# Values matmuls in two column halves, and the stacks of queries and keys loaded from two queues

## The chip, the cores and the metric

The kernel runs on one core of a Trainium2 chip. The metric is the device time of one execution in microseconds, the median of several runs. All rows shown come from one profiled execution.

## The reference

One transformer block on `x` of shape 4 x 1024 x 256: attention with 16 heads of 16 dimensions and rotary position embedding, a layer norm, a mixture of 16 experts with two chosen per token and a shared expert, and a second layer norm. The change touches only the attention:

```python
qkv = (x @ w_qkv).reshape(Bc, Lc, 3, H, HD)
q, k, v = (qkv[:, :, 0], qkv[:, :, 1], qkv[:, :, 2])
q = rope(jnp.transpose(q, (0, 2, 1, 3)), Lc)
k = rope(jnp.transpose(k, (0, 2, 1, 3)), Lc)
v = jnp.transpose(v, (0, 2, 1, 3))
att = jnp.einsum('bhqd,bhkd->bhqk', q, k) * scale
att = jax.nn.softmax(att, axis=-1)
out = jnp.einsum('bhqk,bhkd->bhqd', att, v)
```

## The kernel before, in words

The attention works in 16 units, each of one batch and four heads (`HG = 4`). A unit has 16 steps (`STEPS`): eight key tiles of 128 keys for each of two halves of 512 queries. The loop of every engine runs over t, the number of the step over all units (256 steps), with a lead of 11 steps ahead of it.

In a step TensorE issues, for each of the four heads n, one **score** matmul (`score`, L279: 128 keys by 512 queries) into one of three PSUM banks (`RING = 3`), and beside it one **maxima** matmul (`maxima`, L293) for a step 11 steps later. Score and maxima of one turn use different rows of the array; the text calls the two a pair. ScalarE takes the exponential of each score bank into `probs` (L409) and so frees the bank. A score waits until the bank of three before it is free. VectorE reduces every two maxima matmuls to a negated row maximum (L458), from two PSUM groups of 1024 columns (`GROUP_RING = 2`).

After its four pairs TensorE issues the **values** matmuls of the step before (`values`, L311): v times probs, accumulated in `acc_ps` over the eight key tiles of a half. They wait until the fourth exponential of the step before is done (`bank_freed` of `at["score", t, HG - 1]`), and with a new accumulation until ScalarE has copied the old one out (`acc_copied`, L416). `values` already works on two halves of 256 columns, one call for each; each call is four heads, and the trace shows two records for each head's matmul. Behind the values, in some steps, stand extras: projections of q and k for the unit after the next (L322; steps 2, 3, 4 and 6 of a unit, none in the last two units), of v (L329), a transpose of the maxima (L336) and, once in eight steps (`turned_at`), four transposes of the copied accumulator (L343).

The scores are taken in higher precision: each rotated value is split into a high part `part0` and a low part `part1` (by VectorE for the first unit, by GpSimd in `rope` for the others). For each head the **stack** of keys `k_st` holds the rows high, low, high and that of queries `q_st` the rows high, high, low (16 rows each), so that one matmul over 48 rows sums three products. Two more rows carry the maxima. SyncE loads these stacks: `load_stacks(w)` issues 24 transfers for unit w, 64 KB each, 12 of keys and 12 of queries in turn, after the split of the unit (`lo_done`) and after the last score of the unit two before (`bank_filled`), whose buffers it fills again. The first maxima of unit w, in the sixth step of unit w - 1, wait for all 24 (`stack_loaded`). GpSimd waits for the same signal before it writes the parts of the unit after.

SyncE's queue also holds, in this order around a load: the swaps of neighbouring rows for the rotation (`swap`, L213) and the placing of the maxima into `q_st` (`place_negmax`, L237). GpSimd's holds `rope` and the clearing of rows in HBM (`clear_rows`, L523).

Of the kernel before, what the change touches and what calls it, by code (L numbers as in the profile page):

```python
# [6 lines left out]
P = 128  # L7
# [5 lines left out]
HG = 4  # L13
# [13 lines left out]
PARTS = 2  # L27
SLOTS = 3
Q_SLOT = [0, 0, 1]
K_SLOT = [0, 1, 0]  # L30
ROWS = SLOTS * HD
# [89 lines left out]
def attention(nc, x_t, w_units, cos_t, sin_t, eye, attn, rows_dram, spare_ids):  # L121
# [6 lines left out]
    with ExitStack() as ctx:  # L128
# [22 lines left out]
        roped = sb("roped", [P, HALF])  # L151
        part = [sb(f"part{n}", [P, L]) for n in range(PARTS)]
        v_sb = [sb(f"v_sb{p}", [P, KT, HEADS, VW]) for p in range(2)]
# [36 lines left out]
        lo_done = sem("lo_done")  # L190
        stack_loaded = sem("stack_loaded")
        negmax_hi = sem("negmax_hi")
# [7 lines left out]

        STACK = 2 * SLOTS * HG * 16
        PLACED = 2 * M_ROWS * 16

        @block.sync
        def _(sp):
# [8 lines left out]

            def load_stacks(w):
                if w == 0:
                    sp.wait_ge(first_split, 2)
                    sp.wait_ge(stacks_set, 2)
                else:
                    sp.wait_ge(lo_done, w * 2)  # L220
                if w >= 2:
                    sp.wait_ge(bank_filled, at["score", (w - 1) * STEPS - 1, HG - 1] + 1)
                for j in range(HG):
                    band, pair = j // 2, j % 2
                    for slot in range(SLOTS):
                        to = band * BAND + slot * HD
                        sp.dma_start(k_st[w % 2][to:to + HD, pair, :],
                                     part[K_SLOT[slot]][(HG + j) * HD:(HG + j + 1) * HD, :]).then_inc(stack_loaded, 16)
                        sp.dma_start(q_st[w % 2][to:to + HD, :, pair, :],
                                     part[Q_SLOT[slot]][j * HD:(j + 1) * HD, :].rearrange("d (a t) -> d a t", a=2)).then_inc(stack_loaded, 16)  # L230

# [14 lines left out]
            sp.dma_start(ids[:, :], spare_ids).then_inc(ids_loaded, 16)  # L246
            load_stacks(0)
            for h in range(2):
                swap(1, h)
            place_negmax(0, 0)  # L250
            for u in range(UNITS):
                w = u + 2
                if u + 1 < UNITS:
                    load_stacks(u + 1)
                if w < UNITS:
                    swap(w, 0)
                place_negmax(u, 1)
                if w < UNITS:
                    swap(w, 1)
                    if w % GROUPS == GROUPS - 1 and w + 1 < UNITS:  # L260
                        sp.wait_ge(bank_filled, at["qk", w, 3] + 1)
                        load_x((w + 1) // GROUPS)
                if u + 1 < UNITS:
                    place_negmax(u + 1, 0)

        @block.tensor
        def _(pe):
# [16 lines left out]
            def maxima(r, i, kh):  # L284
                w, m = r // STEPS, r % STEPS
                if m == 0 and i == 0 and kh == 0:
                    pe.wait_ge(stack_loaded, (w + 1) * STACK)
                n = at["group", r, i]
# [61 lines left out]
            for t in range(-LEAD, ALL_STEPS + 2):  # L350
                scoring, r = 0 <= t < ALL_STEPS, t + LEAD
                if scoring:
                    for i in range(2):
                        for kh in range(2):
                            score(t, 2 * i + kh)
                            if r < ALL_STEPS:
                                maxima(r, i, kh)
                    if t >= 1:
                        for i in range(2):
                            values(t - 1, i)  # L360
                else:
                    if r < ALL_STEPS:
                        for kh in range(2):
                            for i in range(2):
                                maxima(r, i, kh)
                    if t == ALL_STEPS:
                        for i in range(2):
                            values(t - 1, i)
# [65 lines left out]
        def _(dve):  # L434
            swap_mask = [lane ^ 1 for lane in range(32)]

            def first_rope(h):
# [10 lines left out]
                dve.wait_ge(first_roped, h + 1)  # L448
                nc.vector.tensor_copy(part[0][:, cols].bitcast(F32R), probs[1][:, h, :]).then_inc(first_step, 1)
                dve.wait_ge(first_step, 3 * h + 3)  # L450
                nc.vector.tensor_tensor(part[1][:, cols].bitcast(F32R), probs[1][:, h, :], part[0][:, cols], ALU.subtract)\
                    .then_inc(first_split, 1)
# [47 lines left out]
        def _(pool):  # L500
            def rope(w, h):
# [8 lines left out]
                pool.wait_ge(roped_done, k + 1)  # L510
                pool.wait_ge(stack_loaded, w * STACK)
                nc.gpsimd.tensor_copy(part[0][:, cols].bitcast(F32R), roped[:, :]).then_inc(hi_done, 1)
                pool.wait_ge(hi_done, k + 1)
                nc.gpsimd.tensor_tensor(part[1][:, cols].bitcast(F32R), roped[:, :], part[0][:, cols], ALU.subtract).then_inc(lo_done, 1)

# [9 lines left out]
            for p in range(2):  # L525
                nc.gpsimd.memset(v_sb[p][:, :, :, :], 0.0).then_inc(v_cleared, 1)
            pool.wait_ge(v_cleared, 2)
            for p in range(2):
# [6 lines left out]
            for h in range(2):  # L535
                rope(1, h)
            for u in range(UNITS):
                if u + 2 < UNITS:
                    for h in range(2):
# [846 lines left out]
```

## Time and profile before

| what | value |
|---|---|
| median of the 3 runs shown | 1318.07 us (1316.71 to 1323.45) |
| time of the profiled execution | 1312.18 us |
| its span, first to last instruction | 1310.3 us |
| TensorE busy | 1065.0 us, 81% |
| VectorE busy | 860.9 us, 66% |
| ScalarE busy | 700.6 us, 53% |
| GpSimd busy | 382.3 us, 29% |
| mean granted TensorE clock | 0.912 of full |

The busy times are unions of instructions, and a matmul that is in flight counts as busy though the next could overlap it; so 81% is no measure of how much room is left. The attention ends near 867 us; the rest of the span is the output projection, the routing, the experts and their sum, which the change leaves as they are.

### The profile page before, as it was taken

To read this page: it belongs to the slowest core of one execution; us is meant where nothing else is said; L and a number is where in the kernel's file an instruction comes from. 1 tells how busy PE (TensorE), PEld (TensorE's weight loads), DVE (VectorE), ACT (ScalarE), POOL (GpSimd) and SP (SyncE) were. 2 spreads that over 40 slices of the span, in tenths; PEclk is the share of its full clock that TensorE was granted. 3 is DMA by queue.
4 is the path that set the end of the run, shared out by engine and by line. 5 is a ranking of instruction groups with operands and counts; after the bars stand their busy time and mean duration, and the time that the engine had idled before them with its cause. 6 is when DMAs were issued, how large, how long until landed. Compare 5 with 4: busy or idle time off the path is not lost. (4 is left out here: it accounts for less than half of the span.)

```text
span 1310.3 us, 23367 instructions
## 1 busy us (share of the span) xinstructions
PE 1065.0 (81%) x8081; PEld 620.8 (47%) x8083; DVE 860.9 (66%) x1294; ACT 700.6 (53%) x1467; POOL 382.3 (29%) x406
## 2 busy tenths in 40 slices
PE   1789999999999999999999998969717749999400
PEld 1444444444444444444444444438706537777300
DVE  3678878678787778787778796507473214445287
ACT  0157777677777777777777776743202213333113
POOL 3321321312311303303303210003107744556343
PEclk7889999999999999999999998989758869999755
DMA  4132231231331321430321340014397864444297
GB/s 127 29 62 57 88 66 44 64 58 47 101 59 37 79 49 42 102 71 30 66 56 52 66 103 9 3 43 129 107 295 240 261 199 133 141 148 154 94 353 245
DMA packets 99868, 134.59 MB, mean 103 GB/s; under 512 B 13760, under 2 KB 78656, under 8 KB 99776
## 3 DMA queue, kind: packets, MB, share of 16 engines
q1 hardware_dynamic: 86336, 99.71, 29.9%
q0 software_dynamic: 9216, 29.44, 6.0%
q10 hardware_dynamic: 4224, 4.19, 0.9%
q8 instruction: 59, 0.97, 0.3%
q14 instruction: 33, 0.27, 0.1%
HBM read 57.73 MB, written 42.02 MB: 76 GB/s over the span
## 5 line engine op out<-in xcount | busy, mean ns | idle before, releaser
L458 DVE TENSOR_REDUCE negmax<-maxima_ps 128x1 f32<-128x1024 f32 x512 | 602.8, 1219 | 173.7 <-PE maxima_ps L293 173.2
L409 ACT ACTIVATE probs<-scores_ps 128x512 f32<-128x512 f32 x1024 | 530.3, 603 | 105.1 <-PE scores_ps L279 100.8
L293 PE MATMUL maxima_ps<-k_st,q_st 48*128 48x512 f32 x1024 | 392.0, 471 | 35.8 <-DMA q_st<-part 30.1
L279 PE MATMUL scores_ps<-q_st,k_st 50*128 50x512 f32 x1024 | 382.0, 454 | 32.0 <-ACT probs L409 21.4
L311 PE MATMUL acc_ps<-probs,v_sb 128*32 128x256 f32 x4096 | 276.6, 388 | 0.0
L279 PEld LDWEIGHTS scores_ps<-q_st,k_st 50*128 50x128 f32 x1024 | 170.8, 186 | 215.7 <-ACT probs L409 137.2
L293 PEld LDWEIGHTS maxima_ps<-k_st,q_st 48*128 48x128 f32 x1024 | 168.1, 188 | 66.1 <-issue 25.4
L505 POOL TENSOR_TENSOR term_c<-raw,cos_sb 128x512 f32<-128x512 f32 x30 | 38.2, 1274 | 483.9 <-ACT raw L387 483.9
L311 PEld LDWEIGHTS acc_ps<-probs,v_sb 128*32 128x32 f32 x4096 | 107.3, 109 | 109.2 <-ACT probs L409 50.2
L1091 PE MATMUL gate_up_ps<-weights,rows_t 128*128 x448 | 125.1, 404 | 4.1 <-issue 2.7
L1123 ACT ACTIVATE gate<-gate_up_ps 128x128 f32<-128x128 f32 x112 | 31.1, 278 | 127.7 <-PE gate_up_ps L1091 127.7
L1044 POOL DMA_INDIRECT out_dram<-result,result_row x80 | 77.2, 965 | 71.2 <-ACT result L1137 33.4
L1155 DVE TENSOR_TENSOR hidden<-gate_up_ps,gate 128x128 f32<-128x128 f32 x112 | 32.6, 291 | 98.0 <-ACT gate L1123 96.5
L1091 PEld LDWEIGHTS gate_up_ps<-weights,rows_t 128*128 128x128 f32 x448 | 82.0, 204 | 14.0 <-issue 6.6
L1082 PE MATMUL rows_t_ps<-idn,rows 128*128 128x128 f32 x224 | 46.2, 290 | 48.0 <-DMA rows<-rows_dram 47.6
L387 ACT COPY raw<-scores_ps 128x256 f32<-128x256 f32 x64 | 23.9, 373 | 109.9 <-PE scores_ps L322 109.9
L322 PE MATMUL scores_ps<-xt_sb,w_sb 128*128 128x256 f32 x256 | 74.9, 419 | 8.3 <-DMA w_sb<-in_w_units 8.3
L1149 DVE COPY rows_t<-rows_t_ps 128x256 f32<-128x256 f32 x112 | 47.4, 424 | 48.5 <-PE rows_t_ps L1082 47.7
L1108 PE MATMUL down_ps<-weights,hidden_t 128*128 x224 | 71.8, 404 | 5.5 <-issue 3.5
L1029 POOL DMA_INDIRECT rows_dram<-to_scatter,slot_q x64 | 61.7, 964 | 32.6 <-issue 20.2
L1137 ACT COPY result<-down_ps 128x256 f32<-128x256 f32 x112 | 41.7, 372 | 53.6 <-PE down_ps L1108 42.9
L322 PEld LDWEIGHTS scores_ps<-xt_sb,w_sb 128*128 128x128 f32 x256 | 45.7, 197 | 37.2 <-ACT probs L409 21.8
(116 smaller groups left out, 832.6 us busy)
## 6 DMA issues: line engine op xcount, KB each, us to landing
k_st<-part SPq DMA_DIRECT2D x192, 64.0 KB, 2.3
q_st<-part SPq DMA_DIRECT2D x192, 64.0 KB, 2.4
rows_dram<-blank POOLq DMA_DIRECT2D x16, 642.5 KB, 3.7
rows<-rows_dram SPq DMA_DIRECT2D x20, 514.0 KB, 3.7
to_scatter<-rows_dram SPq DMA_DIRECT2D x16, 512.0 KB, 5.8
routed<-out_dram SPq DMA_DIRECT2D x16, 512.0 KB, 9.4
swapped<-raw SPq DMA_DIRECT2D x60, 128.0 KB, 2.0
xt_sb<-in_x_t SPq DMA_DIRECT2D x4, 1024.0 KB, 5.2
```

The lines of the kernel that those rows point to most:

```text
L279: nc.tensor.matmul(out[:, :], k_st[w % 2][base:base + ROWS + M_ROWS, n % 2, s % KT * P:(s % KT + 1) * P].bitcast(F32R), q_st[w % 2][base:b ...
L293: mm = nc.tensor.matmul(maxima_ps[n % GROUP_RING][:, kh * HALF:(kh + 1) * HALF], q_st[w % 2][base:base + ROWS, qt // 4, j % 2, qt % 4 * P: ...
L311: last = nc.tensor.matmul(acc_ps[j * VW:(j + 1) * VW, cols], v_sb[b % 2][:, kt, g * HG + j, :], probs[t % PROBS][:, j, cols], start=(kt == ...
L322: last = nc.tensor.matmul(out[:, 0:CHUNK], w_sb[:, k, w % GROUPS, 0:2 * HG * HD], xt_sb[:, k, c * CHUNK:(c + 1) * CHUNK], start=(k == 0), ...
L409: nc.scalar.activation(probs[t % PROBS][:, n, :], scores_ps[at["score", t, n] % RING][:, :], ACT.Exp, scale=SCALE).then_inc(bank_freed, 1)
L458: nc.vector.tensor_reduce(negmax[m // KT][:, group_head(m, i), m // 2 % 4:m // 2 % 4 + 1], maxima_ps[n % GROUP_RING][:, :], AX.X, ALU.max, ...
L1029: nc.gpsimd.indirect_dma_start(rows_dram, bass.IndirectOffsetOnAxis(slot_q[par][:, k, t:t + 1], 0), to_scatter[par][:, k, t, :], None).the ...
L1044: nc.gpsimd.indirect_dma_start(out_dram, bass.IndirectOffsetOnAxis(result_row[par][:, t:t + 1], 0), result[par][:, t, :], None).then_inc(d ...
L1082: last = nc.tensor.transpose(rows_t_ps[k % 2][:, c * P:(c + 1) * P], rows[q][:, k % QUAD, c * P:(c + 1) * P], idn[:, :])
L1091: last = nc.tensor.matmul(gate_up_ps[n][:, 0:2 * F], rows_t[n][:, c * P:(c + 1) * P], weights[:, bass.ds(at + c * 2 * F, 2 * F)], start=(c ...
L1108: nc.tensor.matmul(down_ps[n][:, 0:D], hidden_t[n][:, :], weights[:, bass.ds(at + 4 * F, D)], start=True, stop=True).then_inc(down_done, 1)
L1149: nc.vector.tensor_copy(rows_t[k % 2][:, :], rows_t_ps[k % 2][:, 0:D]).then_inc(rows_copied, 1)
```

## The change

The two parts of the split become one tile `part` of shape 128 x 2 x 1024. The rows of the stacks stand in another order: high and low of each dimension in turn, and then the third 16. For keys, one transfer of 128 KB then takes high and low of a head together and a second one of 64 KB the high part again: 8 transfers, from SyncE. For queries there are 12 of 64 KB as before, now issued by GpSimd in `load_q_stack`, the first two into every second row. `load_q_stack(0)` stands behind GpSimd's first memsets, and `load_q_stack(u + 1)` ahead of the rotation of unit u + 2. The single semaphore becomes two, `k_loaded` and `q_loaded`, and TensorE and GpSimd wait for both. In TensorE's loop the two calls of `values` move: the first half stands after the second pair, the second after the fourth.

```diff
-        part = [sb(f"part{n}", [P, L]) for n in range(PARTS)]
+        part = sb("part", [P, PARTS, L])
...
-            def load_stacks(w):
+            def load_k_stack(w):
...
                 for j in range(HG):
-                    band, pair = j // 2, j % 2
-                    for slot in range(SLOTS):
-                        to = band * BAND + slot * HD
-                        sp.dma_start(k_st[w % 2][to:to + HD, pair, :],
-                                     part[K_SLOT[slot]][(HG + j) * HD:(HG + j + 1) * HD, :]).then_inc(stack_loaded, 16)
-                        sp.dma_start(q_st[w % 2][to:to + HD, :, pair, :],
-                                     part[Q_SLOT[slot]][j * HD:(j + 1) * HD, :].rearrange("d (a t) -> d a t", a=2)).then_inc(stack_loaded, 16)
+                    to, pair = j // 2 * BAND, j % 2
+                    rows = slice((HG + j) * HD, (HG + j + 1) * HD)
+                    sp.dma_start(k_st[w % 2][to:to + 2 * HD, pair, :], part[rows, :, :]).then_inc(k_loaded, 16)
+                    sp.dma_start(k_st[w % 2][to + 2 * HD:to + 3 * HD, pair, :], part[rows, 0, :]).then_inc(k_loaded, 16)
...
                 if m == 0 and i == 0 and kh == 0:
-                    pe.wait_ge(stack_loaded, (w + 1) * STACK)
+                    pe.wait_ge(k_loaded, (w + 1) * K_STACK)
+                    pe.wait_ge(q_loaded, (w + 1) * Q_STACK)
...
                             score(t, 2 * i + kh)
                             if r < ALL_STEPS:
                                 maxima(r, i, kh)
-                    if t >= 1:
-                        for i in range(2):
+                        if t >= 1:
                             values(t - 1, i)
...
+            def load_q_stack(w):
+                if w == 0:
+                    pool.wait_ge(first_split, 2)
+                else:
+                    pool.wait_ge(lo_done, w * 2)
+                if w >= 2:
+                    pool.wait_ge(bank_filled, at["score", (w - 1) * STEPS - 1, HG - 1] + 1)
+                for j in range(HG):
+                    to, pair = j // 2 * BAND, j % 2
+                    for n, stack_rows in enumerate((slice(to, to + 2 * HD, 2), slice(to + 1, to + 2 * HD, 2), slice(to + 2 * HD, to + 3 * HD))):
+                        pool.dma_start(q_st[w % 2][stack_rows, :, pair, :],
+                                       part[j * HD:(j + 1) * HD, n // 2, :].rearrange("d (a t) -> d a t", a=2)).then_inc(q_loaded, 16)
...
             for u in range(UNITS):
+                if u + 1 < UNITS:
+                    load_q_stack(u + 1)
                 if u + 2 < UNITS:
                     for h in range(2):
                         rope(u + 2, h)
```

On TensorE, an ordinary step of the kernel before, from the values of one step to those of the next:

```order
L311 MATMUL acc_ps<-probs,v_sb 32x256 x8
L279 MATMUL scores_ps<-q_st,k_st 128x512
L293 MATMUL maxima_ps<-k_st,q_st 128x512
L279 MATMUL scores_ps<-q_st,k_st 128x512
L293 MATMUL maxima_ps<-k_st,q_st 128x512
L279 MATMUL scores_ps<-q_st,k_st 128x512
L293 MATMUL maxima_ps<-k_st,q_st 128x512
L279 MATMUL scores_ps<-q_st,k_st 128x512
L293 MATMUL maxima_ps<-k_st,q_st 128x512
L311 MATMUL acc_ps<-probs,v_sb 32x256 x8
```

The same engine in the changed kernel, from the second half of one step's values to that of the next:

```order
L309 MATMUL acc_ps<-probs,v_sb 32x256 x4
L276 MATMUL scores_ps<-q_st,k_st 128x512
L291 MATMUL maxima_ps<-k_st,q_st 128x512
L276 MATMUL scores_ps<-q_st,k_st 128x512
L291 MATMUL maxima_ps<-k_st,q_st 128x512
L309 MATMUL acc_ps<-probs,v_sb 32x256 x4
L276 MATMUL scores_ps<-q_st,k_st 128x512
L291 MATMUL maxima_ps<-k_st,q_st 128x512
L276 MATMUL scores_ps<-q_st,k_st 128x512
L291 MATMUL maxima_ps<-k_st,q_st 128x512
L309 MATMUL acc_ps<-probs,v_sb 32x256 x4
```

The four pairs are the same; the eight values matmuls stand in two groups of four, and the sequence passes from pairs to values and back twice in a step instead of once.

On GpSimd at the start of the changed kernel (`v_sb` and `blank` are cleared by memsets, the last row is the first of a rotation):

```order
L537 MEMSET v_sb 128x4096 x2
L524 DMA q_st<-part 16x2x512 x12
L541 MEMSET v_sb 128x128 x2
L543 MEMSET blank 128x1285 x2
L502 ISA
L502 TENSOR_TENSOR term_c<-raw,cos_sb 128x512
```

The twelve transfers are new on this queue; the two pairs of memsets and the rotation now stand behind them.

## Rows read from the trace of the kernel before

**Rows 1.** The line of the scores: duration ns min/median/max, first and last start.

```profile
L279 PE MATMUL scores_ps<-q_st,k_st x1024: 385/491/794, 70.6 to 865.2; 50*128 50x512 f32 x171
```

**Rows 2.** Timeline, one step: start us, length us, engine, line, operation, count [idle before].

```profile
118.06 0.49 PE L279 MATMUL scores_ps<-q_st,k_st 50*128 50x512 f32 x1
...
118.40 0.39 PE L279 MATMUL scores_ps<-q_st,k_st 50*128 50x512 f32 x1
...
118.59 2.06 ACT L409 ACTIVATE probs<-scores_ps 128x512 f32<-128x512 f32 x4 [0.54 <-PE scores_ps L279]
118.64 0.39 PE L279 MATMUL scores_ps<-q_st,k_st 50*128 50x512 f32 x1
...
118.86 2.36 DVE L458 TENSOR_REDUCE negmax<-maxima_ps 128x1 f32<-128x1024 f32 x2 [0.25 <-PE maxima_ps L293]
119.24 0.49 PE L279 MATMUL scores_ps<-q_st,k_st 50*128 50x512 f32 x1
...
119.67 1.07 PE L311 MATMUL acc_ps<-probs,v_sb 128*32 128x256 f32 x16
...
120.67 0.49 PE L279 MATMUL scores_ps<-q_st,k_st 50*128 50x512 f32 x1
```

**Rows 3.** Waits of TensorE from 70 to 868 us: us in total, times, longest.

```profile
PE scores_ps L279 <- ACT probs L409: 21.4, 105, 0.5
PE maxima_ps L293 <- DMA q_st<-part: 6.2, 6, 4.0
```

**Rows 4.** Timeline of TensorE in the lead: two pairs of maxima, then a projection.

```profile
45.69 0.73 PE L293 MATMUL maxima_ps<-k_st,q_st 48*128 48x512 f32 x4
46.36 0.48 PE L322 MATMUL scores_ps<-xt_sb,w_sb 128*128 128x256 f32 x1
```

**Rows 5.** Timeline, the last quarter of the same step's values.

```profile
120.34 0.40 PE L311 MATMUL acc_ps<-probs,v_sb 128*32 128x256 f32 x4
```

**Rows 6.** Timeline around the copy of the accumulator and its transposes.

```profile
123.41 0.59 ACT L416 COPY acc_sb<-acc_ps 128x512 f32<-128x512 f32 x1
...
125.98 0.66 PE L343 MATMUL maxima_ps<-eye_f,acc_sb 128*128 128x128 f32 x4
...
126.56 0.50 PE L279 MATMUL scores_ps<-q_st,k_st 50*128 50x512 f32 x1
```

**Rows 7.** Timeline of the first unit's stacks.

```profile
19.79 0.65 SPq L227 DMA_DIRECT2D k_st<-part  x1
...
37.35 1.22 PE L293 MATMUL maxima_ps<-k_st,q_st 48*128 48x512 f32 x4 [23.85 <-DMA q_st<-part]
```

**Rows 8.** Transfers by tile: queue, count, KB each, median us to landing.

```profile
q_st<-part SPq DMA_DIRECT2D x192, 64.0 KB, 2.4
rows_dram<-blank POOLq DMA_DIRECT2D x16, 642.5 KB, 3.7
```

**Rows 9.** Groups by line: busy us, mean ns of one, idle us before.

```profile
L1044 POOL DMA_INDIRECT out_dram<-result,result_row x80 | 77.2, 965 | 71.2 <-ACT result L1137 33.4 <-issue 30.9 <-DMA out_dram<-result,result_row 3.6
...
L523 POOL DMA_DIRECT2D rows_dram<-blank x16 | 9.5, 592 | 4.8 <-POOL blank L521 4.8
```

**Rows 10.** Timeline of GpSimd, one of eight indirect transfers in a row.

```profile
1008.04 0.96 POOL L1029 DMA_INDIRECT rows_dram<-to_scatter,slot_q  x1 [0.30 <-issue]
```

**Rows 11.** Windows: us, busy PE, PEld, DVE, ACT, POOL, clock, DMA share, GB/s.

```profile
119.80:137.40 17.60, 17.04 (x152) 8.72 (x148) 14.10 (x16) 12.42 (x25) 1.27 (x1) 1.00 0.53 88
...
789.60:799.80 10.20, 9.67 (x54) 4.47 (x54) 4.75 (x5) 4.52 (x10) 0.00 (x0) 0.50 0.01 2
```

**Rows 12.** Timeline of unit 14's load and of TensorE's wait for it.

```profile
771.01 0.59 SPq L227 DMA_DIRECT2D k_st<-part  x1
...
785.64 0.50 PE L279 MATMUL scores_ps<-q_st,k_st 50*128 50x512 f32 x1
790.13 0.79 PE L293 MATMUL maxima_ps<-k_st,q_st 48*128 48x512 f32 x1 [3.99 <-DMA q_st<-part]
...
798.47 0.79 PE L279 MATMUL scores_ps<-q_st,k_st 50*128 50x512 f32 x1
```

More of the change, by code:

```diff
@@ L28 @@
 SLOTS = 3
-Q_SLOT = [0, 0, 1]
-K_SLOT = [0, 1, 0]
 ROWS = SLOTS * HD
@@ L190, in attention @@
         lo_done = sem("lo_done")
-        stack_loaded = sem("stack_loaded")
+        k_loaded = sem("k_loaded")
+        q_loaded = sem("q_loaded")
         negmax_hi = sem("negmax_hi")
@@ L199, in attention @@
         block = ctx.enter_context(nc.Block())
-        STACK = 2 * SLOTS * HG * 16
+        K_STACK = 2 * HG * 16
+        Q_STACK = 3 * HG * 16
         PLACED = 2 * M_ROWS * 16
@@ L246, in _ @@
             sp.dma_start(ids[:, :], spare_ids).then_inc(ids_loaded, 16)
-            load_stacks(0)
+            load_k_stack(0)
             for h in range(2):
@@ L253, in _ @@
                 if u + 1 < UNITS:
-                    load_stacks(u + 1)
+                    load_k_stack(u + 1)
                 if w < UNITS:
@@ L448, in first_rope @@
                 dve.wait_ge(first_roped, h + 1)
-                nc.vector.tensor_copy(part[0][:, cols].bitcast(F32R), probs[1][:, h, :]).then_inc(first_step, 1)
+                nc.vector.tensor_copy(part[:, 0, cols].bitcast(F32R), probs[1][:, h, :]).then_inc(first_step, 1)
                 dve.wait_ge(first_step, 3 * h + 3)
-                nc.vector.tensor_tensor(part[1][:, cols].bitcast(F32R), probs[1][:, h, :], part[0][:, cols], ALU.subtract)\
+                nc.vector.tensor_tensor(part[:, 1, cols].bitcast(F32R), probs[1][:, h, :], part[:, 0, cols], ALU.subtract)\
                     .then_inc(first_split, 1)
@@ L510, in rope @@
                 pool.wait_ge(roped_done, k + 1)
-                pool.wait_ge(stack_loaded, w * STACK)
-                nc.gpsimd.tensor_copy(part[0][:, cols].bitcast(F32R), roped[:, :]).then_inc(hi_done, 1)
+                pool.wait_ge(k_loaded, w * K_STACK)
+                pool.wait_ge(q_loaded, w * Q_STACK)
+                nc.gpsimd.tensor_copy(part[:, 0, cols].bitcast(F32R), roped[:, :]).then_inc(hi_done, 1)
                 pool.wait_ge(hi_done, k + 1)
-                nc.gpsimd.tensor_tensor(part[1][:, cols].bitcast(F32R), roped[:, :], part[0][:, cols], ALU.subtract).then_inc(lo_done, 1)
+                nc.gpsimd.tensor_tensor(part[:, 1, cols].bitcast(F32R), roped[:, :], part[:, 0, cols], ALU.subtract).then_inc(lo_done, 1)
+            def load_q_stack(w):
[10 more added lines that the diff above has]
+                                       part[j * HD:(j + 1) * HD, n // 2, :].rearrange("d (a t) -> d a t", a=2)).then_inc(q_loaded, 16)
             routed_rows = rows_dram[T:, :].rearrange("(n p r) c -> n p (r c)", p=P, r=BLANK)
@@ L526, in _ @@
                 nc.gpsimd.memset(v_sb[p][:, :, :, :], 0.0).then_inc(v_cleared, 1)
+            load_q_stack(0)
             pool.wait_ge(v_cleared, 2)
```

## The prediction

> **What bounds the kernel now.** The view of the scores' line says where the time is: its 1024 matmuls, four in each of 256 steps, stand between 70.6 and 865.2 us [rows 1], and what follows that loop is not edited. In the loop the timeline of one step gives the limit. The step begins with the first score matmul at 118.06 and the next begins at 120.67, so it takes 2.61 us [rows 2]. In those 2.61 us ScalarE works 2.06 us (four exponentials from 118.59) and then idles 0.54; VectorE works 2.36 us (two maxima from 118.86) and idles 0.25. Neither is full. TensorE starts its pairs (a score and a maxima matmul that run side by side) at 118.06, 118.40, 118.64 and 119.24, and its values matmuls at 119.67. The third and fourth pair stand 0.60 apart where the second and third stand 0.24 apart. So some 0.36 us of each step is a wait: the fourth score needs the bank that the step's first exponential frees, and that exponential could only start 0.53 us after the first score. Behind it come 1.00 us of values, in which ScalarE gets nothing new. The step is therefore a ring: first score, first exponential, fourth score, all values, next first score; no engine is its bound by busy time. The table of waits has the same: scores on ScalarE's probs 105 times, maxima on the stacks' transfers 6 times, 6.2 us in all, one of them 4.0 us [rows 3].
>
> **The split of the values.** The number of matmuls is the same; only their order on TensorE changes. Half the values now stands after the second pair, half after the fourth. It removes the 0.36 us, since the fourth score now comes long after the first exponential. It adds one more passage from pairs to values and back. I price a half step from rows:
>
> - first pair to second pair, after a return from values: 118.06 to 118.40, 0.34 us [rows 2].
> - second pair to the first value. In the loop of before a pair passes to values in 0.43 us (119.24 to 119.67 [rows 2]), but there the pair had waited, and its weights were loaded late. The nearest row of a pair that did not wait is in the lead: two pairs and the passage to a projection take 45.69 to 46.36, 0.67 us [rows 4], of which the first pair is 0.34, so 0.33 remain. I take 0.33, since the second pair of each half step will not wait either; 0.43 is the other bound, and nothing below the 0.24 of two adjoining pairs can be had.
> - half the values with the return to the pairs. The last quarter starts at 120.34 [rows 5], 0.67 after the first, so a quarter is 0.22, and the return takes 0.33 - 0.22 = 0.11 more. Half the values: 2 x 0.22 + 0.11 = 0.56 (rounded up with the first quarter's weights).
>
> Sum: 0.34 + 0.33 + 0.56 = 1.23 us, and 2.46 us for a step, 0.15 less than 2.61. The steps with a projection or a transpose add their own matmuls to both orders alike.
>
> Does anything else wait at 2.46? Counted from the step's first score: the second half's first score starts at 1.23, the third exponential 0.53 later at 1.76, the fourth some 0.5 later at 2.26 (four in 2.06 us), done near 2.86. The next step's first values need it at 2.46 + 0.67 = 3.13: 0.27 us to spare. The fourth score (1.57) needs the first exponential, which before let it start 1.18 us after the first score. VectorE's 2.36 us fit into 2.46 with 0.1 to spare, and the two groups of maxima now come half a step apart. So the ordinary step is TensorE's own.
>
> One kind of step is not ordinary. After every eighth step ScalarE copies the accumulator (0.59 us) behind its fourth exponential, and the first values of the following step wait for that copy; that same step ends with four transposes [rows 6]. Before, the values stood at the end of the step, over a microsecond behind the copy (123.41 to 124.00). Now the copy starts at 2.26 + 0.50, ends at 3.35, and is needed at 3.13: TensorE waits some 0.27 us with the signal. Then the step's second maxima come at 1.57 + 0.27 = 1.84, their reduction starts 0.46 later (118.40 to 118.86 [rows 2]) and ends 1.2 later at 3.5, while TensorE is through the transposes (0.58 us, 125.98 to 126.56) at 2.46 + 0.27 + 0.58 = 3.31: the next step's first maxima wait for the bank to about 3.6. Ordinary step and this one: 2.46 + 3.60 = 6.06, against 120.67 to 126.56 = 5.89 before; 0.17 lost, 31 times.
>
> Loop: 194 ordinary steps x 0.15 = 29.1 less, 31 x 0.17 = 5.3 more: **23.8 us less**. With 0.13 to 0.17 as the reading error of the step, 20 to 28.
>
> **The stacks.** Before, 24 transfers are issued by SyncE one behind another. At the start the first is issued at 19.79 and TensorE starts its maxima at 37.35, after a wait of 23.85 [rows 7]: 17.55 us, or 0.65 us for an issue and 2.4 us for the last one to land [rows 8]. After, SyncE issues 8 (5.2 us) and GpSimd 12 beside them, so GpSimd sets the end. Its price for so small a plain transfer is in no row. Bounds: 0.59 us, its own instruction for a larger plain transfer [rows 9]; above, 0.96 + 0.30 = 1.26 us, an indirect one with the gap ahead of it [rows 10]. I take 0.59 + 0.30 = 0.89, the plain form's duration with that gap. The twelfth is then issued after 11 x 0.89 = 9.8 us; it lands 2.4 to 3.7 us later [rows 8], and I take 12.5 us for the whole stack. The transfer engines themselves need 0.53 of 17.6 us = 9.3 us for the 24 [rows 11], so 12.5 is not below what they can do. Bounds: 9.3 and 17.6 us.
>
> Start: 17.55 - 12.5 = **5 us less** (0 to 8). GpSimd's memsets move behind the issues, but its next work waits for TensorE's projections anyway; SyncE's next work too.
>
> In the loop, the load of the next unit's stacks starts at the last score of a unit and is needed in the sixth step of the next. With the projections of most units the time is enough but for a few tenths: 6.2 - 4.0 = 2.2 us in five waits [rows 3]. Unit 14 has no projections, so its steps are short: issue at 771.01, needed at 785.64, there at 790.13 [rows 12], a window of 14.6 us. This wait let the clock fall: 789.6 to 799.8 ran at 0.50, that is 1.2 instead of 2.4 GHz [rows 11]. Two steps took 785.64 to 798.47, 12.83 us, where two ordinary ones take 5.22; I take 7.3 as lost (one of them has a transpose of its own). In the new order the window is some 0.4 us shorter, 14.2, and the stack stands after 12.5: no wait, no fall. **9.5 us less** (bounds: at 17.6 us the wait of unit 14 stays, and others get some tenths).
>
> GpSimd's queue: behind the 12 issues stand the next unit's rotation and the clearing of rows. The rotation waits for projections that end with that unit's fourth step, four steps (9.8 us and the projections) after the issues begin; hidden, and the rotated parts are needed only a unit later. SyncE's queue gets 16 x 0.65 = 10 us shorter, and the swaps behind it start no later.
>
> Sum: 23.8 + 5 + 9.5 = 38.3 us. The profiled execution took 1312.2 us, so 1273.9; it lies 5.9 us below the median of the runs, 1318.1, and on that scale the forecast is **1280 us**.
>
> **The rivals.**
>
> *The passage costs 0.43 wherever it stands.* Each passage of the loop's listing from pairs to values reads 0.43 [rows 2]; only the lead speaks for 0.33. Then a half step is 0.34 + 0.43 + 0.56 = 1.33, a step 2.66: 194 x 0.05 = 10 more, the 31 special ones about 0.28 x 31 = 9 more; with the stacks' 14.5 less that is about 1322 us, no change. From 0.37 on the split itself gains nothing.
> The page TensorEngine Tiling (Array Packing) of the Trainium skill, under Key Properties, says that a change of the tiling mode, not of the tile alone, drains TensorE, and the split doubles these changes. The rows agree that each change costs something (the 0.11 of the return); by the rule, if the drain is the whole 0.43, the time is this rival's 1322, by the lead's row it is 1280.
>
> *A wait remains.* VectorE has only 0.1 us to spare, the exponentials 0.27. If the step settles midway, at 2.53, the loop gives 194 x 0.08 - 5.3 = 10 us, and the time is about 1293.
>
> *GpSimd issues at 1.26.* The stack stands after 11 x 1.26 + 3.7 = 17.6 us: the load does not get faster. The start gains nothing, unit 14 still waits 3.4 us with a fall of the clock, the others 0.3 each: about 1297.
>
> *GpSimd is the new late one: slower.* Its 80 indirect transfers of the later stage take (77.2 + 71.2) / 80 = 1.86 us each with the idle time before them [rows 9]. At that price the stack stands after 24.2 us, 13 units wait some 7 us each (needed after about 17.3) and the time is near 1394. It decides from 1.40 us an issue: there 11 x 1.40 + 3.7 = 19.1 us, and 13 x 1.8 of waits with unit 14 and the start eat the rest. Against it: waits of its own stand in that 1.86, and the plain form is 0.59.
>
> **How the numbers follow.** Forecast 0.56 (1272 to 1292 by its own bounds), a wait remains 0.12, GpSimd at 1.26 0.12, passage at 0.43 0.11, GpSimd late 0.09. Half a per cent, about what runs of this kernel can tell apart, is 6.6 us: faster 0.56 + 0.12 + 0.12 = 0.80, same 0.11, slower 0.09. The range takes in the first three and a little below the forecast's own for a better start: 1265 to 1308; it leaves 0.20 out, all above.
>
> **What would show it.** In an ordinary step of the new trace: first scores 2.46 us apart, the passage from second pair to values 0.33, no wait of scores on probs; the accumulator's copy as the releaser of values once in eight steps, those steps near 3.6. Stack issues of GpSimd near 0.9 us apart; TensorE's first maxima near 32.3 us; no wait of maxima for a stack in unit 14 and the clock at 1.00 there. Wrong it is if the passage reads 0.43, if GpSimd's issues stand over 1.2 us apart, or if values wait for the fourth exponential in ordinary steps.

## The result, and the profile of the changed kernel

The changed kernel takes 1278.47 us (median of 4 runs, 1276.87 to 1282.53), beside it the kernel before 1319.72 us (4 runs, 1316.71 to 1323.45): a ratio of 0.969, with an interval of 0.965 to 0.973. In microseconds that is 41 less, by the interval 36 to 46; the sum had said 38.3. The profiled execution of the changed kernel took 1282.53 us, the longest of its four.

The ordinary step, as [rows 2] and [rows 5] of before. Timeline of TensorE in the changed kernel (start us, length us, engine, line, operation, count, idle before):

```profile
119.30 0.49 PE L276 MATMUL scores_ps<-q_st,k_st 50*128 50x512 f32 x1
...
119.64 0.39 PE L276 MATMUL scores_ps<-q_st,k_st 50*128 50x512 f32 x1
...
119.97 0.64 PE L309 MATMUL acc_ps<-probs,v_sb 128*32 128x256 f32 x8
...
120.53 0.49 PE L276 MATMUL scores_ps<-q_st,k_st 50*128 50x512 f32 x1
...
120.87 0.39 PE L276 MATMUL scores_ps<-q_st,k_st 50*128 50x512 f32 x1
...
121.19 0.64 PE L309 MATMUL acc_ps<-probs,v_sb 128*32 128x256 f32 x8
...
121.76 0.49 PE L276 MATMUL scores_ps<-q_st,k_st 50*128 50x512 f32 x1
...
122.77 0.64 PE L309 MATMUL acc_ps<-probs,v_sb 128*32 128x256 f32 x8 [0.28 <-ACT acc_sb L413]
...
124.58 0.66 PE L341 MATMUL maxima_ps<-eye_f,acc_sb 128*128 128x128 f32 x4
...
125.16 0.49 PE L276 MATMUL scores_ps<-q_st,k_st 50*128 50x512 f32 x1
...
125.43 0.50 PE L291 MATMUL maxima_ps<-k_st,q_st 48*128 48x512 f32 x1
```

From 119.30 to 121.76 the step takes 2.46 us, against 2.61. Its parts: first to second pair 0.34, second pair to values 0.33, half the values with the return 0.56, and the same again in the second half (0.34, 0.32, 0.57). The lower rows are the special step, as [rows 6]: the values wait 0.28 us for the accumulator's copy, and after the transposes the maxima start 0.27 us behind their score (125.16, 125.43), because VectorE's bank is still taken (its reduction ends at 125.38).

The waits of TensorE in the changed kernel, from 31 us to 880 us (total us, times, longest us), as [rows 3]:

```profile
PE maxima_ps L291 <- DMA k_st<-part: 18.6, 1, 18.6
PE acc_ps L309 <- ACT acc_sb L413: 8.6, 31, 0.3
```

The scores' wait on the exponentials (105 times before) is gone. The stacks are waited for once, at the start, and no longer in the loop.

The start, as [rows 7]. Timeline of the changed kernel; below it, for a unit with projections and for unit 14 (as [rows 12]), the last score before a load and the first maxima that need it:

```profile
19.59 0.73 SPq L226 DMA_DIRECT2D k_st<-part  x1
19.87 6.25 POOL L524 DMA_DIRECT2D q_st<-part  x12 [12.17 <-DVE part L448]
...
25.46 1.31 SPq L227 DMA_DIRECT2D k_st<-part  x1
...
31.90 1.22 PE L291 MATMUL maxima_ps<-k_st,q_st 48*128 48x512 f32 x4 [18.60 <-DMA k_st<-part]
...
410.66 0.39 PE L276 MATMUL scores_ps<-q_st,k_st 50*128 50x512 f32 x1
...
428.25 0.49 PE L291 MATMUL maxima_ps<-k_st,q_st 48*128 48x512 f32 x1
...
749.29 0.39 PE L276 MATMUL scores_ps<-q_st,k_st 50*128 50x512 f32 x1
...
763.70 0.49 PE L291 MATMUL maxima_ps<-k_st,q_st 48*128 48x512 f32 x1
```

The first stack stands 12.3 us after its first issue (19.59 to 31.90), against 17.55. GpSimd has issued its twelve transfers by 26.1, SyncE its eight by 26.8, and the last of them is there 5 us later. In a unit with projections the first maxima that need the new stack come 17.59 us after the last score that releases its buffers (410.66 to 428.25), in unit 14 they come 14.4 us after it, and neither waits. The clock and the transfer engines in the changed kernel (windows: us, busy PE, PEld, DVE, ACT, POOL, clock, DMA share, GB/s), as [rows 11]:

```profile
19.60:31.90 12.30, 0.00 (x0) 0.03 (x1) 0.00 (x0) 0.00 (x0) 8.96 (x16) 0.50 0.76 128
...
52.10:82.80 30.70, 28.00 (x97) 13.32 (x96) 20.16 (x19) 8.39 (x18) 7.39 (x14) 0.50 0.35 52
...
770.00:800.00 30.00, 29.20 (x277) 11.47 (x273) 28.27 (x29) 25.12 (x49) 0.00 (x0) 1.00 0.01 2
```

The stretch in which before had fallen to 0.50 after unit 14's wait is at full clock. The transfer engines work 0.76 of the time of the first load; before, it was 0.53 to 0.54 of a load. Transfers of the changed kernel (queue, count, KB each, median us to landing), as [rows 8]:

```profile
q_st<-part POOLq DMA_DIRECT2D x192, 64.0 KB, 4.5
...
k_st<-part SPq DMA_DIRECT2D x64, 128.0 KB, 5.2
```

And the group of GpSimd's issues, as [rows 9] (busy us, mean ns of one, idle us before):

```profile
L524 POOL DMA_DIRECT2D q_st<-part x192 | 96.4, 511 | 242.2 <-PE scores_ps L276 229.8 <-DVE part L448 12.2 <-POOL part L512 0.3
```

### The profile page after: what moved, and what is told of

Same layout as the page of the kernel before. It is cut to its first block and busy times, and to the rows that moved or that the text cites. A ratio compares the mean times of both kernels' runs of the same rounds, so it can differ in the third digit from the quotient of the medians.

```text
span 1280.6 us, 23318 instructions
## 1 busy us (share of the span) xinstructions
PE 1070.3 (84%) x8082; PEld 561.4 (44%) x8083; DVE 889.9 (69%) x1294; ACT 722.8 (56%) x1467; POOL 480.0 (37%) x598
## 5 line engine op out<-in xcount | busy, mean ns | idle before, releaser
L455 DVE TENSOR_REDUCE negmax<-maxima_ps 128x1 f32<-128x1024 f32 x512 | 623.5, 1223 | 120.8 <-PE maxima_ps L291 116.7
L406 ACT ACTIVATE probs<-scores_ps 128x512 f32<-128x512 f32 x1024 | 557.2, 597 | 102.1 <-PE scores_ps L276 59.1
L291 PE MATMUL maxima_ps<-k_st,q_st 48*128 48x512 f32 x1024 | 375.9, 456 | 22.0 <-DMA k_st<-part 18.6
L276 PE MATMUL scores_ps<-q_st,k_st 50*128 50x512 f32 x1024 | 377.4, 448 | 0.3 <-DMA q_st<-negmax_t 0.2
L309 PE MATMUL acc_ps<-probs,v_sb 128*32 128x256 f32 x4096 | 328.7, 393 | 9.0 <-ACT acc_sb L413 8.6
L276 PEld LDWEIGHTS scores_ps<-q_st,k_st 50*128 50x128 f32 x1024 | 156.7, 186 | 189.1 <-ACT probs L406 147.3
L524 POOL DMA_DIRECT2D q_st<-part x192 | 96.4, 511 | 242.2 <-PE scores_ps L276 229.8
L291 PEld LDWEIGHTS maxima_ps<-k_st,q_st 48*128 48x128 f32 x1024 | 154.3, 190 | 33.3 <-issue 21.6
L309 PEld LDWEIGHTS acc_ps<-probs,v_sb 128*32 128x32 f32 x4096 | 81.7, 108 | 196.1 <-issue 105.9
L502 POOL TENSOR_TENSOR term_c<-raw,cos_sb 128x512 f32<-128x512 f32 x30 | 38.3, 1277 | 169.5 <-ACT raw L384 169.5
```

What stands on the lines that cost most here:

```text
L276: nc.tensor.matmul(out[:, :], k_st[w % 2][base:base + ROWS + M_ROWS, n % 2, s % KT * P:(s % KT + 1) * P].bitcast(F32R), q_st[w % 2][base:b ...
L291: mm = nc.tensor.matmul(maxima_ps[n % GROUP_RING][:, kh * HALF:(kh + 1) * HALF], q_st[w % 2][base:base + ROWS, qt // 4, j % 2, qt % 4 * P: ...
L309: last = nc.tensor.matmul(acc_ps[j * VW:(j + 1) * VW, cols], v_sb[b % 2][:, kt, g * HG + j, :], probs[t % PROBS][:, j, cols], start=(kt == ...
L406: nc.scalar.activation(probs[t % PROBS][:, n, :], scores_ps[at["score", t, n] % RING][:, :], ACT.Exp, scale=SCALE).then_inc(bank_freed, 1)
L455: nc.vector.tensor_reduce(negmax[m // KT][:, group_head(m, i), m // 2 % 4:m // 2 % 4 + 1], maxima_ps[n % GROUP_RING][:, :], AX.X, ALU.max, ...
L524: pool.dma_start(q_st[w % 2][stack_rows, :, pair, :], part[j * HD:(j + 1) * HD, n // 2, :].rearrange("d (a t) -> d a t", a=2)).then_inc(q_ ...
```

## Experiments

The first four kernels ran beside the kernel before at 1310.81 us (9 runs), the other four on another chip beside it at 1314.95 us (9 runs). Three of them (all values in the middle, quarters, half the bytes) have a single run. The theory: the split is worth 0.15 us a step, the stacks are worth the start and unit 14, and the two add up.

### The split alone

```diff
+                        if t >= 1:
+                            values(t - 1, i)
-                    if t >= 1:
-                        for i in range(2):
-                            values(t - 1, i)
```

(made in the kernel before, with its 24 transfers from SyncE)

> The kernel before with the values split in two halves alone; the 24 transfers stay on SyncE. Theory (the split breaks the ring of score, exponential, fourth score and values): ordinary step 2.46 us instead of 2.61, steps with a new accumulation a little longer, so some 24 us less, of which unit 14 gives about 1 back because its window for the stacks gets shorter: about 1296 us, with the wait for the stack at the start (23.85 us) and in unit 14 (4 to 5 us) as before. Rival (most of the 41 us came from the stacks): 1310 us or more.

It takes 1315.18 us (six runs; 1312.39 without the longest of them, 1330.53), a ratio of 1.003 (0.999 to 1.008): no gain at all, and the theory missed. The step itself is 2.46 us here as well. Waits of TensorE in this kernel from 60 to 880 us:

```profile
PE maxima_ps L293 <- DMA q_st<-part: 13.6, 14, 4.1
```

Two places of its timeline, the last score before a load and the first maxima that need it:

```profile
418.47 0.39 PE L279 MATMUL scores_ps<-q_st,k_st 50*128 50x512 f32 x1
...
438.30 0.50 PE L293 MATMUL maxima_ps<-k_st,q_st 48*128 48x512 f32 x1 [1.74 <-DMA q_st<-part]
```

Two windows of it:

```profile
638.80:649.00 10.20, 10.20 (x53) 3.75 (x51) 4.85 (x5) 4.96 (x10) 4.96 (x5) 0.50 0.04 14
789.00:809.40 20.40, 19.59 (x108) 6.47 (x108) 10.41 (x9) 10.12 (x19) 0.00 (x0) 0.50 0.01 2
```

The table of waits has the stacks late in 14 places instead of 6, and after two of the waits the clock falls, after unit 14's for 20.4 us instead of 10.2. Not every wait is followed by a fall: behind the 1.74 us at 438.30 the clock stays at 1.00, so what makes it fall is not shown. In the order of the split, work without a wait leaves 17.59 us between release and need (410.66 to 428.25 above). The load of 24 takes 18.4 to 19.8 us from release to use here (418.47 to 438.30 is 19.83), so it is 0.8 to 2.2 us late in the units with projections, and in unit 14, whose steps are shorter, TensorE waits 4.1 us. In the order of before that stretch was some 18.4 us, since the last score of a step stood 1.43 us ahead of its end (119.24 and 120.67 in [rows 2]) and now 0.9 (120.87 and 121.76), and since the five steps behind it took 16.9 us and now take 16.7. The stacks alone, next, have the order of before and no wait for a stack, and there the stretch is 18.36 us (415.74 to 434.09). So the split took 0.77 us from the work that covers the load.

The load was too long for its cover before the split too, by more than the six places say. In the kernel before, the first maxima of all 14 units from unit 2 on start 0.04 us behind the landing of the stack's last transfer, 18.4 to 19.7 us after the release. One of them, whose release is at 368.36:

```profile
387.85 0.49 PE L293 MATMUL maxima_ps<-k_st,q_st 48*128 48x512 f32 x1 [0.62 <-DMA q_st<-part]
```

An estimate of where the split's gain went, from the lengths of the units in the two profiles (first score to the first of the next unit): some 10 us (0.77 in each of 13 units with projections) into the load, and 8 to 9 into the clock: unit 11, with the first fall, takes 56.6 us where the others of its kind take 51.6 to 53.1, and unit 14 takes 55.0 where it took 51.4.

### The stacks alone

```diff
-                        if t >= 1:
-                            values(t - 1, i)
+                    if t >= 1:
+                        for i in range(2):
+                            values(t - 1, i)
```

(made in the changed kernel)

> The changed kernel with the values unsplit again, at the end of the step: the stacks' part alone. Theory: ordinary step 2.61 us, TensorE's first maxima near 32 us, no wait for a stack in unit 14 and no fall of the clock there: 14 to 15 us less than before, about 1305 us. Rival (the stacks gain only at the start, 5 us): about 1315 us.

1296.41 us, ratio 0.991 (0.987 to 0.994), 14.4 us less than before: as expected. The scores' line of this kernel (duration ns min/median/max, first and last start us):

```profile
L276 PE MATMUL scores_ps<-q_st,k_st x1024: 385/491/792, 66.8 to 851.1; 50*128 50x512 f32 x171
```

From the first to the last score 784.3 us, against 865.2 - 70.6 = 794.6 [rows 1]: the loop gives 10.3 us, where the sum had 9.5. The start gives 3.8 at the first score. The ring is still there, as its waits say:

```profile
PE scores_ps L276 <- ACT probs L407: 27.4, 141, 0.5
```

### All values in the middle of the step

```diff
-                        if t >= 1:
-                            values(t - 1, i)
+                        if t >= 1 and i == 0:
+                            for half in range(2):
+                                values(t - 1, half)
```

> The changed kernel with all values of a step behind the second pair: one passage from pairs to values in a step, as before the change, and not two. Theory of the ring: the values now wait for the fourth exponential of the step before, which itself waits for the third score behind the values: 1.00 us of values + 0.53 + 0.49 + 0.62 of exponentials = 2.65 to 2.70 us a step, so about 50 us more than the changed kernel, near 1330 us, with values waiting on probs in every step. Rival (the step is TensorE's own work and passages are what counts): one passage less saves 0.3 us, VectorE's 2.36 becomes the bound, 2.36 to 2.40 us a step and about 1262 us.

One run, 1320.65 us. Timeline of TensorE, a step from one block of values to the next: its first, third and fourth pair, and the first pair of the next step.

```profile
116.56 0.50 PE L276 MATMUL scores_ps<-q_st,k_st 50*128 50x512 f32 x1
...
117.13 0.40 PE L276 MATMUL scores_ps<-q_st,k_st 50*128 50x512 f32 x1
...
117.74 0.49 PE L276 MATMUL scores_ps<-q_st,k_st 50*128 50x512 f32 x1
...
...
119.23 0.50 PE L276 MATMUL scores_ps<-q_st,k_st 50*128 50x512 f32 x1
```

A step is 2.67 us, as the theory had it, and again the fourth pair of the row comes 0.61 us behind the third. The wait is another than the one expected: the scores wait for the exponentials 108 times (22.3 us in all), the values once. One passage a step instead of two, and yet 0.21 us longer: what the split earns is that no four pairs stand in a row with three banks, not the place of the values.

### The values in quarters

```diff
-                        if t >= 1:
-                            values(t - 1, i)
+                            if t >= 1:
+                                values(t - 1, 2 * i + kh)
...
-                cols = slice(half * (HALF // 2), (half + 1) * (HALF // 2))
+                cols = slice(half * (HALF // 4), (half + 1) * (HALF // 4))
```

> The changed kernel with the values in four column quarters, one behind each pair: four passages in a step instead of two. Theory (a passage there and back costs about 0.31 us and nothing hides it at 2.46): 2.46 + 2 x 0.31 = 3.08 us for an ordinary step, some 140 to 160 us more than the changed kernel, near 1425 us. Rival (passages are hidden in waits, and it is the spreading of work that helps): 2.46 us or less, 1280 us or less.

One run, 1514.5 us. Timeline of TensorE at full clock, one pair with its quarter, and the same pair one step later:

```profile
220.03 0.50 PE L276 MATMUL scores_ps<-q_st,k_st 50*128 50x512 f32 x1
...
220.47 0.43 PE L309 MATMUL acc_ps<-probs,v_sb 128*32 128x128 f32 x8
...
223.19 0.50 PE L276 MATMUL scores_ps<-q_st,k_st 50*128 50x512 f32 x1
```

Two windows of this kernel at its low clock:

```profile
58.20:177.70 119.50, 116.62 (x774) 47.80 (x774) 56.79 (x55) 48.96 (x86) 19.75 (x28) 0.50 0.18 35
1034.40:1089.00 54.60, 48.00 (x313) 22.55 (x314) 1.36 (x4) 18.29 (x31) 2.12 (x3) 0.50 0.09 26
```

A step takes 3.16 us (220.03 to 223.19), 0.70 more than in halves for two more passages there and back, so 0.35 us for each, near the expectation of 0.31. The 0.35 holds more than the passage, since the values are also twice as many matmuls of half the columns. And the passage itself has two prices: here, where each pair stands alone between values, a pair passes to values in 0.44 us (220.03 to 220.47) without having waited, and in the changed kernel the second of two pairs passes in 0.33. The weights show a difference that goes with it: a lone pair's are loaded from its own start on (220.03), those of a second pair ahead of it (at 119.41 for the pair at 119.64).

The time was missed by some 90 us. About 40 of them lie in the steps: at full clock a unit takes 11.7 us more than in halves (58.3 against 46.6, 62.6 against 50.8), 187 us for 16 units, where some 147 were expected. Most of the rest, some 50 us by the lengths of the first two units and the last, is the clock, which stood at 0.50 (1.2 GHz) for 119.5 us at the loop's beginning and for 54.6 us from its last unit on. Why it stayed low is not settled.

### Half the bytes of the keys

```diff
-k_st[w % 2][to:to + 2 * HD, pair, :], part[rows, :, :]
+k_st[w % 2][to:to + 2 * HD, pair, 0:HALF], part[rows, :, 0:HALF]
```

(and the same for the third 16 rows; every issue stays, and the kernel leaves out the second half of the keys)

> The changed kernel with each transfer of keys cut to the first 512 of 1024 columns, so the other half of the keys' stack holds no keys: the same 8 and 12 issues, but 1.15 MB for a stack instead of 1.53 MB. Theory (the 16 transfer engines set the end of a stack, since they were busy 0.76 of the 12.3 us from the first issue to the first maxima): that stretch falls to about 9.5 us, and the queries' transfers land sooner than their 4.5 us though nothing of theirs changed. Rival (transfers that GpSimd issues land late of themselves): the queries still take 4.5 us to land, and the stretch stays above 11 us.

One run, 1278.27 us. Timeline of its start:

```profile
19.90 0.73 SPq L226 DMA_DIRECT2D k_st<-part  x1
20.18 6.22 POOL L524 DMA_DIRECT2D q_st<-part  x12 [12.48 <-DVE part L448]
...
29.84 1.22 PE L291 MATMUL maxima_ps<-k_st,q_st 48*128 48x512 f32 x4 [15.68 <-DMA q_st<-part]
```

Its transfers of queries, of which nothing was changed:

```profile
q_st<-part POOLq DMA_DIRECT2D x192, 64.0 KB, 3.3
```

With the same 20 issues and GpSimd's twelve still in 6.22 us, the stack stands after 9.9 us instead of 12.3, and the queries land in 3.3 us instead of 4.5. So in the changed kernel the bytes set the end, and not GpSimd's issues or a slow landing of its own. With half the bytes that is over: the transfer engines work 0.56 of those 9.9 us, and the last to land is GpSimd's twelfth.

### All transfers from SyncE, keys merged

```diff
+                    for n, stack_rows in enumerate((slice(to, to + 2 * HD, 2), slice(to + 1, to + 2 * HD, 2), slice(to + 2 * HD, to + 3 * HD))):
+                        sp.dma_start(q_st[w % 2][stack_rows, :, pair, :], ...).then_inc(q_loaded, 16)
...
-                if u + 1 < UNITS:
-                    load_q_stack(u + 1)
```

> The changed kernel with the 12 transfers of queries put back on SyncE, each head's behind its keys: 20 issues in one queue, merged keys, split values. Theory (issue time on one queue is what the second queue saves): 20 x 0.65 + 2.4 = 15.4 us for a stack instead of 12.3, first maxima near 35 us; in the loop the stack comes 1 to 2 us too late only in unit 14, whose window is some 14 us: 3 to 8 us more than the changed kernel. Rival (merging the keys' transfers is enough, the engines set the end anyway): 12.3 us, and the time of the changed kernel.

1288.39 us, ratio 0.980 (0.975 to 0.986), 9.6 us above the changed kernel on that chip, where 3 to 8 were expected. Timeline, the end of the first load:

```profile
20.30 0.73 SPq L226 DMA_DIRECT2D k_st<-part  x1
...
31.35 1.89 SPq L229 DMA_DIRECT2D q_st<-part  x3
...
35.10 1.22 PE L294 MATMUL maxima_ps<-k_st,q_st 48*128 48x512 f32 x4 [20.69 <-DMA q_st<-part]
```

A window behind the load for unit 15:

```profile
767.30:777.50 10.20, 10.20 (x59) 3.19 (x57) 5.70 (x5) 5.19 (x10) 0.00 (x0) 0.50 0.01 2
```

Twenty issues in one queue end at 33.2, and the last transfer is used 1.9 us later: 14.8 us, set by the queue. That is enough for the units with projections and too long for unit 14, where a wait of 1.0 us is followed by 10.2 us at half clock. So four fewer issues already save most of what the loop gains beside the split alone (first to last score 771.6 us, against 797.3 there and 764.4 in the changed kernel), and the second queue takes the start from 14.8 to 12.3 us and unit 14's wait away.

### The first half of the values later in the special steps

```diff
+                            if t >= 1 and 2 * i + kh == (2 if (t - 1) % KT == 0 else 1):
+                                values(t - 1, 0)
+                    if t >= 1:
+                        values(t - 1, 1)
-                        if t >= 1:
-                            values(t - 1, i)
```

> The changed kernel, but in the step that begins a new accumulation (one in eight) the first half of the values stands behind the third pair instead of the second. Theory (there the first half waits 0.34 us for ScalarE's copy of the old accumulator, 8.6 us in all by the changed kernel's table of waits): the wait falls to 0.1 us or less, at the same number of passages, and what the second maxima of that step lose is won too: 8 to 12 us less than the changed kernel. Rival (the wait is only moved: the next step's first maxima wait for their bank instead): 3 us less or none.

1278.81 us, ratio 0.973 (0.969 to 0.977): the changed kernel itself ran at 1278.79 beside it. The theory missed (the wait it counted on is 0.28 us a time, not 0.34), and the rival was right. Timeline of a special step:

```profile
119.52 0.49 PE L276 MATMUL scores_ps<-q_st,k_st 50*128 50x512 f32 x1
...
120.09 0.39 PE L276 MATMUL scores_ps<-q_st,k_st 50*128 50x512 f32 x1
120.37 0.49 PE L291 MATMUL maxima_ps<-k_st,q_st 48*128 48x512 f32 x1
...
122.96 0.50 PE L276 MATMUL scores_ps<-q_st,k_st 50*128 50x512 f32 x1
```

The wait on the copy is gone, but the third pair's maxima now wait 0.28 us for VectorE's bank (120.09, 120.37), and the step takes 3.44 us against 3.40. With both engines that near to full (in the changed kernel VectorE works 28.27 us and ScalarE 25.12 of the 30.00 from 770 us on), a wait of TensorE removed in front of one is found again in front of the other.

### The changed kernel once more

The changed kernel without an edit, for comparison on the second chip.

> The changed kernel itself, beside the others on one chip. Every theory: 0.97 of the kernel before; it is the measure for the runs beside it.

1278.79 us, ratio 0.972 (0.968 to 0.977), 36 us less. The scores' line of this execution (span 1272.9 us), and below it that of the profiled execution shown first (span 1280.6 us):

```profile
L276 PE MATMUL scores_ps<-q_st,k_st x1024: 388/491/793, 65.3 to 829.7; 50*128 50x512 f32 x171
```

```profile
L276 PE MATMUL scores_ps<-q_st,k_st x1024: 388/491/794, 67.8 to 833.7; 50*128 50x512 f32 x171
```

A window of it at the beginning of the loop:

```profile
63.90:77.60 13.70, 12.85 (x60) 5.31 (x60) 9.61 (x9) 6.70 (x12) 0.00 (x0) 0.50 0.39 58
```

Here the clock is low for 13.7 us at the loop's beginning; in the profiled execution shown first it was low for 30.7 us at that place. Of the 7.7 us between the two spans 4.0 lie ahead of the last score, where the low clock is, and 3.7 behind it. The sum is compared with both.

## Why the prediction came out as it did

Where the time went, in us of each profiled execution. The scores' first start, the stretch to their last start, and what follows to the end of the span:

| | before | stacks alone | changed | changed, once more | predicted change |
|---|---|---|---|---|---|
| first score | 70.6 | 66.8 | 67.8 | 65.3 | -5 |
| first to last score | 794.6 | 784.3 | 765.9 | 764.4 | -33.3 |
| rest of the span | 445.1 | 440.4 | 446.9 | 443.2 | 0 |
| span | 1310.3 | 1291.5 | 1280.6 | 1272.9 | -38.3 |

By its two profiles the changed kernel has 29.7 and 37.4 us less span than before: 2.8 and 5.3 ahead of the loop, 28.7 and 30.2 in it. Behind it, where nothing was edited, the first has 1.8 more and the second 1.9 less, as much as profiles differ there. So the total came out close, with the loop 3 to 5 us short of its sum.

**The ordinary step** was right in each of its parts: 0.34, 0.33, 0.56, and 2.46 in all. The choice of the lead's row for the passage, 0.33 and not the 0.43 of the loop's, decided it. The reason given for it holds in part: the 0.43 goes with a pair whose weights are loaded only at its own start, and no wait is needed for that, as the lone pairs of the quarters show (0.44). The second pair of each half step is not such a pair. The rivals of the dear passage and of a wait that remains (2.53) are out. The page TensorEngine Tiling (Array Packing) of the Trainium skill, under Key Properties, says that a change of the tiling mode drains TensorE; the quarters agree that each passage there and back costs, 0.35 us with the finer values matmuls. The split still pays, because it cuts a ring that cost 0.36 and lengthened every step.

**The special step** has the wait foreseen (0.28 against 0.27), and the late maxima behind the transposes. The pair of steps is 2.46 + 3.40, and 0.27 more on the following step's maxima: 6.13 against 6.06, together some 2 us over 31 times.

**The split's sum** was 23.8 us and measured 784.3 - 764.4 = 19.9 between the kernels with and without it (18.4 with the other profile). Two of the missing 4 us are the special steps. The rest is the first unit, which the sum had counted like the others: it takes 50.1 us without the split and 50.2 with it, and part of it runs at half clock, 8.4 us without the split and 12.3 with it, so the split and the clock are not told apart there.

**The start** came out at 12.3 us against 12.5, but by another way: here the step failed that said GpSimd sets the end. Its issue was taken at 0.89 us and takes 0.51, its landing at 2.4 to 3.7 and takes 4.5, and the keys' 5.2. The two errors cancel, so the nearness of 12.3 to 12.5 is luck. What ends last is a transfer of SyncE's, and half the keys' bytes bring 2.4 us, so the transfer engines set the end, at a share of 0.76 of the time. Their work alone, the lower bound of 9.3 us, was the row to weigh more: 0.76 of 12.3 us is 9.3 again. Both rivals that lived on GpSimd's issue price (1.26 and above 1.40 us) are out by 0.51. The page DMA: Bandwidth & Descriptors of the Trainium skill, under Issuing engines are not separate DMA queues, says that transfers of several engines share the same sixteen transfer engines and that a second issuer saves only issuing time, usually small beside the transfer. The landing that grew from 2.4 to 5 us agrees with the sharing; of the 17.55 us of before, however, issuing in one queue was the larger part.

**The stacks in the loop** were right: 10.3 us against 9.5, unit 14 without wait and at full clock.

**The cover of the other units** was mis-sized. The prediction had the window some 0.4 us shorter by the new order and, if the load got no faster, other units late by 0.3 us each, 1297 in all. It took the load at the 17.55 us of the start and its lateness from the table's five waits, 2.2 us in all, but in the loop that load takes 17.8 to 19.1 us from its first issue to its use, and it ended last in every unit from unit 2 on. The window is 0.8 shorter (18.36 to 17.59), and with the load of before the units wait 0.8 us and more each, with two falls of the clock: the split alone is worth nothing. So the parts don't add up as the sum did it. Alone they give 0 and 14 us, together 36 to 41; in the sum, where the faster load was granted, this didn't show.

## What to carry to other kernels

A faster loop also shortens the time that hides its loads: before an order of work is judged by its step, compare each load's release-to-use time in the new order with the load's own length, or the gain turns into a wait (here all of it, and a lower clock besides). When a ring of a few buffers makes the last of a group wait, splitting the group costs one more passage and its return, and the trace has that price where a group of the same form passes on (here 0.33 us behind two pairs, 0.44 behind one). For a load that is a row of issues, count both ends: the time that the queue needs to issue it (24 x 0.65 us) and the time that the transfer engines need for its bytes (0.53 of 17.6 us, 9.3 us). A second queue can help at most down to the second, and here it came to 12.3. A table of waits can hide a load that ends last: compare its landing with its first use.

## What the runs showed of the hardware

- GpSimd issues these plain 64 KB transfers every 0.51 us (0.50 to 0.74 over all 192), at the same pace with all the keys' bytes and with half of them. SyncE took up to 1.31 us for an issue in the first load of the changed kernel, at a share of the transfer engines of 0.76; with half the keys' bytes, at 0.56, its issues of the first load took 0.58 to 0.73 us.
- The granted clock at the loop's beginning differs from one execution of the same kernel to another (0.50 for 13.7 or for 30.7 us). With the values in quarters it stayed there for 119.5 us, though TensorE was busy in 116.6 of them.
- A pair whose weights are loaded only from its own start passes on to the values in 0.43 us (the kernel before, behind a wait) to 0.44 us (the quarters, without one), the second of two pairs without a wait in 0.33.
